# Doubling the token chunk of a dense mixture-of-experts stage from 256 to 512 columns

## What was changed

CM goes from 256 to 512, so NCM, the iterations of a pair, from 8 to 4. A 128 x 256 f32 accumulator is half a PSUM bank; before, output tiles 2j and 2j+1 shared bank j (four banks in use), and after, each output tile has a bank of its own (all eight in use), with the start and stop flags of the accumulation set for each tile. The two Zb buffers keep their distance of 8192 bytes, which NT * CM bf16 elements at CM = 512 now fill; rwrep grows from 512 to 1024 bytes a partition, and the expert weights move up by 1024 bytes. The bias matmuls, the additions into ACC and the rwrep loads become half as many and twice as wide.

```diff
@@ -19,7 +19,7 @@
 NC2 = L // C2
 C3 = 512
 NC3 = L // C3
-CM = 256
+CM = 512
 NCM = L // CM
 F = 4096
 E = 8
@@ -247,10 +247,10 @@
     zone = l3o[0]
     Zb = [at(f"Zb{i}", [128, NT * CM], BF16, off=zone + i * 8192)
           for i in range(2)]
-    rwrep2 = [at(f"rwrep{i}", [128, CM], BF16, off=zone + 16384 + i * 512)
+    rwrep2 = [at(f"rwrep{i}", [128, CM], BF16, off=zone + 16384 + i * 1024)
               for i in range(2)]
     x2in_oc = at("x2in_oc", [128, NT * C3], F32, off=zone)
-    wexp_base = ((zone + 17408 + 31) & ~31)
+    wexp_base = ((zone + 18432 + 31) & ~31)
     WexpR = [at(f"WexpR{i}", [128, NT * D], BF16,
                 off=wexp_base + i * 16384) for i in range(3)]
     assert wexp_base + 3 * 16384 <= CAP, wexp_base
@@ -1308,16 +1308,13 @@
                             inst = None
                             wbuf = WexpR[ex % 3]
                             for i in range(NT):
-                                bt = bk[i // 2]
-                                off = (i % 2) * CM
                                 for kt in range(NT):
                                     inst = e.matmul(
-                                        bt[:, off:off + CM],
+                                        bk[i][:, 0:CM],
                                         wbuf[:, kt * D + i * 128:
                                              kt * D + i * 128 + 128],
                                         Zb[ei][:, kt * CM: kt * CM + CM],
-                                        start=(ei == 0 and kt == 0 and
-                                               i % 2 == 0),
+                                        start=(ei == 0 and kt == 0),
                                         stop=False)
                             return inst
                         P.op("tensor", f_pm, waits=pm_w,
@@ -1327,16 +1324,14 @@
                             def f_pmc(e, ex=ex, ei=ei, i=i):
                                 inst = None
                                 wbuf = WexpR[ex % 3]
-                                bt = bk[i // 2]
-                                off = (i % 2) * CM
                                 for kt in range(NT):
                                     inst = e.matmul(
-                                        bt[:, off:off + CM],
+                                        bk[i][:, 0:CM],
                                         wbuf[:, kt * D + i * 128:
                                              kt * D + i * 128 + 128],
                                         Zb[ei][:, kt * CM: kt * CM + CM],
                                         start=False,
-                                        stop=(kt == NT - 1 and i % 2 == 1))
+                                        stop=(kt == NT - 1))
                                 return inst
                             P.op("tensor", f_pmc,
                                  waits=(pm_w if i == 0 else []),
@@ -1344,13 +1339,11 @@
                 if p == 0:
                     for i in range(NT):
                         def f_bias(e, c3=c3, i=i):
-                            bt = bk[i // 2]
-                            off = (i % 2) * CM
                             return e.matmul(
-                                bt[:, off:off + CM],
+                                bk[i][:, 0:CM],
                                 bexp_sb[0:E, i * 128: i * 128 + 128],
                                 bass.AP(rwT_sb, c3 * CM, [[L, E], [1, CM]]),
-                                start=False, stop=(i % 2 == 1))
+                                start=False, stop=True)
                         P.op("tensor", f_bias,
                              waits=([(cRWT, 16), (cGB, cGB.n)] if i == 0
                                     else []),
@@ -1358,11 +1351,9 @@
                 P.op("tensor", lambda e: e.drain(), incs=[(cPMM, 1)],
                      tag=f"pmdr{p}_{c3}")
                 for i in range(NT):
-                    bt = bk[i // 2]
-                    off = (i % 2) * CM
                     P.op("vector",
-                         lambda e, i=i, bt=bt, off=off, c3=c3: e.tensor_tensor(
-                             accsl(i, c3 * CM, CM), bt[:, off:off + CM],
+                         lambda e, i=i, c3=c3: e.tensor_tensor(
+                             accsl(i, c3 * CM, CM), bk[i][:, 0:CM],
                              accsl(i, c3 * CM, CM), ALU.add),
                          waits=[(cPMM, NCM * p + c3 + 1)],
                          incs=[(cPEV, 1)],
```

## The program it belongs to

```python
router_logits = jnp.einsum('bsd,ed->bse', x, W_router) + b_router
router_weights = jax.nn.softmax(router_logits, axis=-1)
topk_w, topk_idx = jax.lax.top_k(router_weights, 2)
...
router_weights = sparse.at[b_idx, s_idx, topk_idx].set(topk_w)
expert_out = jnp.einsum('bsd,eod->bseo', x, W_experts) + b_experts
return jnp.einsum('bseo,bse->bso', expert_out, router_weights)
```

## Where the time went without the edit

| what | before |
| --- | --- |
| time, median of 3 runs | 3452.01 us |
| profiled execution: its time; span of its slowest core (core 5) | 3456.81 us; 3455.3 us |
| spans of the 8 cores in it | 3405.2 to 3455.3 us |
| TensorE matmul, weight load | 1764.5 us (51%), 1225.1 us (35%) |
| VectorE, ScalarE, GpSimd | 800.3 us (23%), 514.0 us (15%), 332.5 us (10%) |
| TensorE idle at line 1314 for Zb of line 1288, over all iterations | 138.6 us |

### One profiled run, no edit

One profiled execution on the slowest core, in us unless ns is written; L12 is line 12 of the kernel. 1 busy time (PEld: TensorE's weight loads), 2 busy tenths in 40 slices (PEclk: granted clock), 3 DMA queues, 4 the chain that ended last, 5 costly groups with the idle time before them and its releaser, 6 DMA issues.

```text
span 3455.3 us, 34093 instructions; the slowest of 8 cores (3405.2 to 3455.3 us)
## 1 busy us (share of the span) xinstructions
PE 1764.5 (51%) x11888; PEld 1225.1 (35%) x11888; DVE 800.3 (23%) x1853; ACT 514.0 (15%) x1316; POOL 332.5 (10%) x599
## 2 busy tenths in 40 slices
PE   1454544444244545363636354515437777777733
PEld 0232323233133324242524242303226666666500
DVE  1434433434101101111010111111142222222233
ACT  0221222221011211111221112112210000000021
POOL 1122122122200000000010100011200000000000
PEclk9766766667578788787969696955558888888855
DMA  8200000000740000000000000042111131312011
GB/s 137 35 25 25 25 25 11 14 25 13 130 65 25 1 25 1 25 1 25 1 25 1 25 4 22 13 97 97 55 19 8 7 56 7 55 13 26 4 49 49
DMA packets 85305, 109.23 MB, mean 32 GB/s; under 512 B 10378, under 2 KB 51338, under 8 KB 85138
## 3 DMA queue, kind: packets, MB, share of 16 engines
q0 software_dynamic: 22000, 44.07, 8.1%
q1 hardware_dynamic: 63138, 62.99, 7.5%
HBM read 121.74 MB, written 25.17 MB: 43 GB/s over the span
## 4 chain that ended last, share of the span: by engine, by line
PE 27%; DVE 17%; DMA 13%; issue 12%; ACT 11%; PEld 11%; PEldq 2%; POOL 2%; another core or an unknown queue 2%; ACTq 2%; DVEq 1%; SPq 0%; POOLq 0%
PE bk L618 11%; PE bk L1000 8%; PEld bk L1314 7%; PEld bk L1333 3%; DMA x_hbm<-x2cr 3%; ACT kk L979 3%; DMA xnew_hbm<-xnr 3%; PE bk L395 2%; PE bk L310 2%; DMA xstg<-xT 2%; DVE kk L985 2%; DVE ACC L1364 2%; PEldq L1358 2%; PE bk L400 2%
## 5 line engine op out<-in xcount | busy, mean ns | idle before, releaser
L1314 PE MATMUL bk<-Zb,WexpR 128*128 128x256 bf16 x2560 | 350.8, 309 | 138.6 <-DVE Zb L1288 138.6
L1000 PE MATMUL bk<-kk,Wfv_q 128*128 128x256 bf16 x1984 | 262.8, 276 | 281.0 <-DVE kk L985 281.0
L1314 PEld LDWEIGHTS bk<-Zb,WexpR 128*128 128x128 bf16 x2560 | 280.8, 111 | 208.5 <-issue 146.6
L1000 PEld LDWEIGHTS bk<-kk,Wfv_q 128*128 128x128 bf16 x1984 | 178.7, 98 | 365.1 <-issue 345.3
L618 PE MATMUL bk<-ym,Wfk_q 128*128 128x256 bf16 x2048 | 274.4, 278 | 1.3 <-ACT rtmp L950 1.3
L985 DVE TENSOR_TENSOR kk<-kk 128x256 bf16<-128x256 bf16 x256 | 74.8, 292 | 850.6 <-ACT kk L979 850.6
L618 PEld LDWEIGHTS bk<-ym,Wfk_q 128*128 128x128 bf16 x2048 | 204.0, 100 | 30.5 <-issue 3.2
L1364 DVE TENSOR_TENSOR ACC<-bk,ACC 128x256 f32<-128x256 f32 x256 | 87.6, 413 | 514.6 <-PEq L1358 514.6
L979 ACT ACTIVATE kk<-bk 128x256 bf16<-128x256 f32 x256 | 98.2, 384 | 661.3 <-PE bk L618 661.3
L1333 PE MATMUL bk<-Zb,WexpR 128*128 128x256 bf16 x1536 | 176.7, 277 | 8.9 <-DMA WexpR<-WexpT 8.9
L618 PE MATMUL bk<-xm_k,Wk_sb 128*128 128x256 bf16 x512 | 80.2, 310 | 169.1 <-DVE xm_k L597 130.0
(11 more groups left out here) (131 smaller groups left out, 2272.5 us busy)
## 6 DMA issues: line engine op xcount, KB each, us to landing
WexpR<-WexpT POOLq DMA_DIRECT2D x8, 2048.0 KB, 22.1
Wfk_q<-Wfk POOLq DMA_DIRECT2D x4, 2048.0 KB, 55.4
x_c<-xT SPq DMA_DIRECT2D x8, 1024.0 KB, 8.0
xnew_hbm<-xnr SPq DMA_DIRECT2D x64, 128.0 KB, 1.9
xnin<-xnew_hbm SPq DMA_DIRECT2D x8, 1024.0 KB, 6.5
Wfv_q<-Wfv POOLq DMA_DIRECT2D x4, 2048.0 KB, 63.8
x_hbm<-x2cr SPq DMA_DIRECT2D x64, 128.0 KB, 1.8
x2in_oc<-x_hbm SPq DMA_DIRECT2D x4, 2048.0 KB, 9.2
```

Of the source, the lines that this page charges most:

```text
L1000: inst = e.matmul(bt[:, off:off + C2], Wfv_q[q][:, (j % 8) * D + i * 128: (j % 8) * D + i * 128 + 128], kk2[jj % 2][:, 0:C2], start=(jj == ...
L1314: inst = e.matmul(bt[:, off:off + CM], wbuf[:, kt * D + i * 128: kt * D + i * 128 + 128], Zb[ei][:, kt * CM: kt * CM + CM], start=(ei == 0 ...
```

## Measured

Faster: a run takes 1.7% less time than it did.

The changed kernel takes 3391.45 us (median of 10 runs, 3387.34 to 3404.86) against 3451.22 us (3443.92 to 3468.52): a ratio of 0.9827, 95% interval 0.981 to 0.9845, or 60 us less (53 to 66).

The account below looks back on a forecast made before the run. TensorE was taken to set the mixture stage's pace, idling between iterations. Slow starts 40, waits 12 and weights 14, minus 4 for longer ends, save about 62 us: 3390 us expected, range 3374 to 3412.

Parts of the forecast that it names:

- Slow starts: Mixture stage, first matmuls after each gap: half clock costs 2.5 us each; sixteen fewer save 40 us.
- Waits: TensorE idle between iterations: gap grows from 4.25 to 7.6 to 8.2 us, count halves; 8 to 17 us saved, 12 summed.
- Matmul width: Expert matmuls: nothing won, since 256 columns take close to 0.11 us and 512 should take twice that.
- The weights at pair boundaries: Three pair boundaries: second expert's weights, late by 8.9 us in sum plus slow starts, arrive in time; about 14 us saved.
- The strongest way to the other side: Longer gaps hold half clock longer, 6.5 us lost sixteen times: clock's gain becomes 24 us loss, about 3470 us; slower 0.02.
- the longer first multiply and last additions: First Zb and last eight additions of the mixture stage, longer with nothing beside them: 4 us lost.

## Review

### Why the prediction was right

The forecast was 3390 us, from 62 us saved; measured were 3391.45 us and 60 us saved. The main cause of the gain is that the mixture stage has 16 gaps between its iterations instead of 32, and that TensorE pays for each gap twice: it waits for VectorE's additions and the next multiply, and it then starts at half clock. The wait grew nearly in proportion to the chunk (4.25 to 7.46 us), so halving the count gave little there; the slow start hardly grew (2.0 to 2.2 us), so halving the count nearly halved it. Of the 53.5 us by which the stage became shorter on a median core, some 27 to 31 us are slow starts and 17 us are waiting. The mechanism was right; that the sum came within 2 us of the measured gain is in part luck, since two terms were each some 10 us too large and others made up for them.

- **Slow starts, the largest term, were priced too high.** The prediction took 2.5 us for each, from one pair of rows, and 40 us for sixteen. On a median core the matmuls behind gaps lost 62.5 us to 32 starts before and 35.6 us to 16 after, against groups at full clock: 27 us saved (31 us with the wide matmuls split in two again). That they belong to the gaps is shown both ways. With sixteen gaps of 4.9 us put back into the changed kernel it took 3496.99 us, 26 us more than the added waits account for, and the clock fell to 0.50 in a gap that was put back. With the gaps taken away at the old chunk of 256 the kernel took 3288.32 us, and the clock stood at 1.00 through 100 us of matmuls. The Trainium skill, page "TensorE: Matmul & The Clock Gate", section "HAM oscillation — how this bites in real kernels", describes a loop whose waits let the clock drop, so that every iteration begins slow; the traces here agree, with about 2 us for each start.
- **Waits.** The prediction had a gap growing from 4.25 to 7.6 to 8.2 us and 8 to 17 us saved in sum, 12 in the total. The gap measured 7.46 us and the waits fell from 138.8 to 122.1 us, 16.7 us saved. An addition of 512 columns advanced every 0.60 us (the eight took 4.88 us, the last alone 0.68), so the additions stayed pipelined as before.
- **Matmul width wins next to nothing.** That was the prediction's claim, from the spacing of 256-column matmuls. With the changed kernel's matmuls split in two again it took 3395.97 us, a ratio of 0.984 against the change's 0.983, and the stage 614.3 us against 614.5. At full clock the same work took 14.14 us split and 13.98 whole, some 5 us over the stage, which slow starts that were shorter with split matmuls gave back. The spacing works out at (7.15 - 0.27) / 63 = 0.109 us for 256 columns and (13.98 - 0.38) / 63 = 0.216 us for 512. The Trainium skill, the same page, section "Back-to-back issue gap", gives columns / 2.4 GHz + 2.5 ns for an isolated matmul at full clock, 109 and 216 ns; the trace agrees with that, and not with the 131 ns that the section names as the sustained spacing of 512-column matmuls.
- **The banks are no part of it.** With one bank for each output tile and the chunk still 256, the kernel took 3449.86 us beside 3448.97 of the kernel before.
- **The weights at pair boundaries were mis-sized.** The prediction counted 14 us for second experts whose weights came late, read on the slowest core of the profiled execution. That core lost 8.9 us in this wait and needed 13.6 us more than the median core for the stage; the other seven lost 2.4 to 3.4 us, and the changed kernel's median core nothing. It was not that core alone: with the chunk still 256 and one bank for each output tile, three other cores lost 7.8 to 8.1 us. So the weights do come late at the old chunk, but on some of the cores only, and the prediction took it for all.
- **The strongest way to the other side did not come.** It was that a longer gap would hold the clock at half for longer, at 6.5 us lost for each start. On a median core the loss was 2.2 us behind gaps of 7.46 us and 2.0 us behind gaps of 4.25 us.

Besides the waits for weights (2.4 us) the terms leave 5 to 9 us of the stage's busy time that the prediction had not counted, about 5 of them perhaps the wider matmuls. The 4 us that it charged for the longer first multiply and last additions were not measured by themselves. The whole kernel gained 60 us, with an interval of 53 to 66, and the stage 53.5. The time is that of the slowest core, which stood some 16 us above the median core before (13 executions) and 14 us after (11), so the spread of the cores makes up about 2 of the missing 7 us. The rest lies within the interval and stays open.

### What to carry to other kernels

Where an engine stops at every iteration, split the price of a stop into what grows with the tile (copying out, preparing the next operand) and what hardly does (here about 2 us of half clock): a larger tile saves the second part, and little of the first. If buffers and banks allow it, take the stop away instead; at the old chunk that brought 160 us, against 60 for the larger one. Read a wait on several cores before pricing it: here the slowest core of one execution lost 8.9 us in a wait that cost a median core 2.4. And price a repeated loss from the sum over all its occurrences: one pair of rows gave 2.5 us for a start here, the sum over thirty-two gave 2.0.

### What the runs showed of the hardware

The slow start cost about the same behind gaps of different length: 2.0 us on average behind 4.25 us of idle time, 1.7 us behind 4.93 and 2.2 us behind 7.46. In the gap of 7.46 us that is shown, the clock still read 1.00 between 3 and 5 us after the last matmul and then fell to 0.50; in the gap of 4.93 us that was put back it had fallen by 3.5 us after it. In both it read 1.00 again by 6 us after the first matmul of the next group.

Dense matmuls could hold the full clock: with the gaps taken away core 0 was busy for 98 us out of 100 at a granted clock of 1.00, and over 70 us of the same stage all eight cores read 1.00. They did not always: with the chunk at 256 and one bank for each output tile, two cores read 0.81 in matmuls through a stretch of some 160 us of this stage, and 64 matmuls took 8.57 us instead of 7.15. No run here tells what the difference comes from.

In the Trainium skill, page "TensorE: Matmul & The Clock Gate", the section "Loop structure matters more than you think" has a copy out of PSUM as something that does not cool TensorE down where the next iteration's matmuls follow immediately. Here they did not follow, because they waited for the copy, and the clock fell; it stayed at 1.00 once two sets of banks took turns and the operand was made one iteration ahead.
